# The 64-row passes of two neighbouring expert tiles done together in a vision tower kernel

## The chip, the cores and the metric

The kernel runs on the 8 cores of one Trainium2 chip. Every core works on its own sixteen images and no core talks to another. The time is that of the slowest core in microseconds (us) of device time. On each core five engines run their own instruction streams and meet through semaphores: TensorE (PE) multiplies, VectorE (DVE) and ScalarE (ACT) do elementwise work, GpSimd (POOL) does elementwise work more slowly, and SyncE (SP) issues DMAs.

## The reference

For 128 images of 224 x 224 x 3:

- patches of 16 x 16 x 3 are embedded to 196 tokens of 192 channels, with a position added;
- a layer norm and then a Mamba-2 block: one projection, a causal convolution with SiLU, a selective scan with 6 heads of 64 channels and a state of 64, a gate, an RMS norm, an output projection, a second sigmoid gate and the residual;
- a layer norm and then a mixture of experts. For each token `x` and each expert it computes `silu(x @ gate) * (x @ up) @ down`, with 192 channels in and out and 384 hidden channels. One expert is shared and three are routed; the two best of the three get a weight from a sigmoid router, and everything is added to the residual.

All inputs and outputs are 32-bit floats.

## The kernel before

A core takes its sixteen images as 8 groups of two images (392 tokens). Products that must be accurate are split: a 32-bit operand becomes a 16-bit high part and a 16-bit low part, and a product is the sum of high times high, low times high and high times low, all added up in one accumulator bank of PSUM (the memory that TensorE writes).

The experts are what the change touches. The gate and up weights of four experts with 384 hidden channels are 12 tiles of 128 hidden channels; tile `t` is step `f0` to `f11` of a group. For each tile TensorE makes a gate product and an up product of 128 x 392 (`expert`, lines 1521 to 1541). The 192 input channels are 128 and 64. The first 128 channels take three passes (lines 1535 to 1537). The last 64 channels are packed: their high and low parts stand above each other in 128 rows of `fb_hl`, so that one full pass does two products (line 1538). What is left, the low weights of these 64 channels, needs only 64 rows. So the gate's remainder is done in rows 0 to 63 of the array and the up's in rows 64 to 127, at the same time, as a pair (lines 1540 and 1541), which also closes both accumulators. A tile is thus eight full passes and one concurrent pair.

The tiles take turns on two pairs of banks, `gate_ps[t % 2]` and `up_ps[t % 2]`. When the gate is complete (`gate_full`), ScalarE makes its tanh (`expert` of ScalarE, line 759); VectorE multiplies it with the gate (`expert_gate`, line 1210, also in step `f`), and in its step `h` with the up product (`expert_hidden`, line 1219). After `h` of a tile both of its banks are free, which is counted by `fh_ready`. ScalarE and GpSimd then split the product into high and low parts (lines 766 to 770), and the steps `d00` to `d31` multiply it by the down weights (lines 1543 to 1561).

The order of all work is one list that every engine walks, taking the steps that it has a part in (`SCHEDULE`, lines 154 to 157): a prologue and an epilogue written out by hand, and between them `ORDER` (lines 81 to 88) for each turn. A turn mixes the experts of one group with the projections, convolution and scan of the groups after it. An engine does its steps strictly in that order, and a wait holds up everything behind it on its engine. Around tiles 5 to 9 the list reads:

```
f5 x0 x1 w4 cb5 conv0 soft2 w5 soft3 h5 s0 f6 soft4 z0 comb9 h6 soft5 y1 comb10 d01 soft6 f7 y2 s1 x2 s2
conv1 soft7 h7 soft8 soft9 f8 soft10 sz0 d10 oa gate ob h8 soft11 glow silu0 f9 ss z1 soft12 h9
```

On TensorE `x0` to `x2`, `z0` to `z2` are projections of five passes (lines 1287 to 1291), `y0` to `y2` the scan's products (lines 1447 and 1449), `oa` and `ob` the output projection (line 1469), `ss` a sum of squares that waits for GpSimd (line 1480), `ow0` and `ow1` the output rows (lines 1498 and 1500), `g0` and `g1` the products of lines 1410 and 1412. On VectorE `conv` is line 1006, `y` line 1087 and `w` line 1067.

Of the kernel before, what the change touches and what calls it, by code (L numbers as in the profile page):

```python
# [28 lines left out]
T = SEQS * TOKENS  # L29
# [3 lines left out]
KA, KB = 128, 64  # L33
# [186 lines left out]
def build(nc, D):  # L220
    with ExitStack() as ctx:
        def sb(name, shape, dt=F32):
            return ctx.enter_context(nc.sbuf_tensor(name, shape, dt))

        def sem(name):
            return ctx.enter_context(nc.semaphore(name))
# [4 lines left out]
        gate_ps = [ctx.enter_context(nc.psum_tensor(f"gate{b}", [128, 512], F32)) for b in range(2)]  # L231
        up_ps = [ctx.enter_context(nc.psum_tensor(f"up{b}", [128, 512], F32)) for b in range(2)]
# [18 lines left out]
        cols = sb("cols", [128, COLS])  # L251
# [3 lines left out]
        gua_hi = [sb(f"{n}a_hi", [KA, EXPERTS * FF], F16) for n in ("wg", "wu")]  # L255
        gua_lo = [sb(f"{n}a_lo", [KA, EXPERTS * FF], F16) for n in ("wg", "wu")]
        gub_hi = [sb(f"{n}b_hi", [128, EXPERTS * FF], F16) for n in ("wg", "wu")]
        gub_lo = sb("wgub_lo", [128, EXPERTS * FF], F16)
# [52 lines left out]
        fa_hi, fa_lo, fb_hl = sb("fa_hi", [KA, T], F16), sb("fa_lo", [KA, T], F16), sb("fb_hl", [128, T], F16)  # L311
        fb_up = sb("fb_up", [128, T], F16)
# [62 lines left out]
        gate_full, up_full = Count(sem("gate_full"), FTILES), Count(sem("up_full"), FTILES)  # L375
        ft_ready = Count(sem("expert_tanh"), FTILES)
        fg_ready = Count(sem("fg_ready"), FTILES)
        fh_ready = Count(sem("fh_ready"), FTILES)
# [889 lines left out]
        def _(pe):  # L1268
            M = nc.tensor.matmul
# [233 lines left out]
            def f_ready(g, u=None):  # L1503

                for part in latest(g, "t2a", "t2b", before=u):
                    pe.wait_ge(emptied.sem(part, g), emptied.at(part, g))
# [14 lines left out]
            def expert(g, t):  # L1521

                if t == FTILES:
                    return
                if t == 0:
                    f_ready(g)
                    if g == 0:
                        pe.wait_ge(piece_hi, len(pieces))
                        pe.wait_ge(piece_lo, len(pieces))
                if fh_ready.any(g, t + 1 - 2):  # L1530
                    pe.wait_ge(fh_ready.sem, fh_ready.at(g, t + 1 - 2))
                cols = slice(t * 128, (t + 1) * 128)
                out = gate_ps[t % 2][:, 0:T], up_ps[t % 2][:, 0:T]
                for w in range(2):
                    M(out[w], gua_hi[w][:, cols], fa_hi[:, :], start=True, stop=False, skip_group_check=True)  # L1535
                    M(out[w], gua_lo[w][:, cols], fa_hi[:, :], start=False, stop=False, skip_group_check=True)
                    M(out[w], gua_hi[w][:, cols], fa_lo[:, :], start=False, stop=False, skip_group_check=True)
                    M(out[w], gub_hi[w][:, cols], fb_hl[:, :], start=False, stop=False, skip_group_check=True)

                M(out[0], gub_lo[0:KB, cols], fb_hl[0:KB, :], start=False, stop=True, skip_group_check=True).then_inc(gate_full.sem, 1)  # L1540
                M(out[1], gub_lo[KB:128, cols], fb_up[KB:128, :], start=False, stop=True, skip_group_check=True).then_inc(up_full.sem, 1)

            def down(g, e, s):

                n = SEQS * e + s
                if s == 0:
                    pe.wait_ge(flo_ready.sem, flo_ready.at(g, NF * (e + 1)))
                    pe.wait_ge(fhi_ready.sem, fhi_ready.at(g, NF * (e + 1)))
                if down_free.any(g, n):
                    pe.wait_ge(down_free.sem, down_free.at(g, n))  # L1550
                for j in range(2 * s, min(2 * s + 2, late_tiles(g))):
                    m = 128 if j < FULL else RESTS
                    out = down_ps[0:m, (j % 2) * MODEL:(j % 2 + 1) * MODEL]
                    for k in range(NF):
                        w = slice((NF * e + k) * MODEL, (NF * e + k + 1) * MODEL)
                        hi, lo = (x[:, e % 2, k, j * 128:(j + 1) * 128] for x in (fh_hi, fh_lo)) if j < FULL else (
                            x[:, NF * e + k, :] for x in (resth_hi, resth_lo))
                        M(out, hi, down_hi[:, w], start=(k == 0), stop=False, skip_group_check=True)  # L1558
                        M(out, hi, down_lo[:, w], start=False, stop=False, skip_group_check=True)  # L1559
                        ins = M(out, lo, down_hi[:, w], start=False, stop=(k == NF - 1), skip_group_check=True)  # L1560
                ins.then_inc(down_full.sem, 1)
# [16 lines left out]
            for t in range(FTILES + 1):  # L1578
                steps[f"f{t}"] = lambda g, t=t: expert(g, t)
# [66 lines left out]
```

## Time and profile before

| | |
|---|---|
| time, three runs | 656.42, 659.06 and 659.06 us, median 659.06 |
| span of the profiled execution, slowest core | 649.0 us (all cores 643.1 to 649.0) |
| TensorE matmuls | busy 577.9 us, 89% |
| TensorE weight loads | busy 386.1 us, 59% |
| VectorE | busy 524.0 us, 81% |
| ScalarE | busy 361.9 us, 56% |
| GpSimd | busy 317.9 us, 49% |
| TensorE's clock | granted 0.908 of full speed on average on that core |

The span runs from the first to the last instruction of the program; the time of a run is taken around it, and the profiled execution has no time of its own beside its span. A busy share is an average over parts of the program that are limited by different things: a prologue of some 130 us that loads and splits the weights, turns of about 72 us, and an epilogue. The durations of matmuls overlap, since each one starts while the one before is still draining, so what one costs in a stream is read from the starts of two that follow each other and not from its duration.

### The profile page before, as it was taken

To read this page: it belongs to the slowest core of one execution; us is meant where nothing else is said; L and a number is where in the kernel's file an instruction comes from. 1 tells how busy PE (TensorE), PEld (TensorE's weight loads), DVE (VectorE), ACT (ScalarE), POOL (GpSimd) and SP (SyncE) were. 2 spreads that over 40 slices of the span, in tenths; PEclk is the share of its full clock that TensorE was granted. 3 is DMA by queue.
4 is the path that set the end of the run, shared out by engine and by line. 5 is a ranking of instruction groups with operands and counts; after the bars stand their busy time and mean duration, and the time that the engine had idled before them with its cause. 6 is when DMAs were issued, how large, how long until landed. Compare 5 with 4: busy or idle time off the path is not lost.

```text
span 649.0 us, 12611 instructions; the slowest of 8 cores (643.1 to 649.0 us)
## 1 busy us (share of the span) xinstructions
PE 577.9 (89%) x4437; PEld 386.1 (59%) x4437; DVE 524.0 (81%) x1249; ACT 361.9 (56%) x909; POOL 317.9 (49%) x344
## 2 busy tenths in 40 slices
PE   1857597999979999999899989999899989899996
PEld 1734364756647655865567656865586656565664
DVE  2789978879989995899779995999889776876573
ACT  2346475477645862687455763586467645662431
POOL 6564624435724773348524672348543462464342
PEclk9768578889989996999789996999999988897999
DMA  8542100000003000020002000020000000100000
GB/s 238 178 132 100 59 18 2 19 3 2 1 0 113 1 1 2 25 88 3 1 1 81 33 1 2 29 86 1 2 21 19 2 2 1 38 2 1 20 19 22
DMA packets 9734, 22.11 MB, mean 34 GB/s; under 512 B 1382, under 2 KB 4582, under 8 KB 9672
## 3 DMA queue, kind: packets, MB, share of 16 engines
q1 hardware_dynamic: 9672, 21.31, 10.4%
q8 instruction: 35, 0.57, 0.4%
q14 instruction: 27, 0.22, 0.1%
HBM read 16.49 MB, written 2.41 MB: 29 GB/s over the span
## 4 chain that ended last, share of the span: by engine, by line
PE 42%; DVE 33%; issue 10%; ACT 6%; POOL 5%; DMA 2%; SPq 1%; DVEq 0%; ACTq 0%; POOLq 0%
DVE conv L1006 7%; PE down L1558 3%; DVE cs L1033 3%; PE mix L1500 3%; PE mix L1498 3%; PE down L1560 2%; PE down L1559 2%; PE mix L1447 2%; DVE fh L1219 2%; DVE sp L965 2%; DVE wgt L1067 2%; DMA zt<-in_w 2%; POOL y L551 2%; PE gate L1540 2%; DVE ft L1210 2%
## 5 line engine op out<-in xcount | busy, mean ns | idle before, releaser
L759 ACT ACTIVATE ft<-gate 128x392 f32<-128x392 f32 x96 | 47.5, 495 | 105.8 <-PE gate L1540 104.2
L570 POOL TENSOR_TENSOR fh_lo<-fh,fh_hi 128x384 f16<-128x384 f32 x96 | 89.1, 928 | 0.0
L1006 DVE SCALAR_TENSOR_TENSOR conv<-xpad,cols,conv 128x392 f32<-128x392 f32 x96 | 77.5, 808 | 4.0 <-ACT conv L644 1.1
L568 POOL TENSOR_TENSOR resth_lo<-fh,resth_hi 128x8 f16<-128x8 f32 x96 | 29.0, 302 | 104.1 <-ACT fh_hi L767 103.6
L1210 DVE SCALAR_TENSOR_TENSOR ft<-ft,gate 128x392 f32<-128x392 f32 x96 | 53.5, 557 | 31.9 <-ACT ft L759 31.2
L1558 PE MATMUL down<-down_hi,fh_hi 128*128 128x192 f16 x288 | 72.7, 252 | 5.2 <-DVE acc L1233 2.3
L1560 PE MATMUL down<-down_hi,fh_lo 128*128 128x192 f16 x288 | 72.3, 251 | 0.0
L1559 PE MATMUL down<-down_lo,fh_hi 128*128 128x192 f16 x288 | 72.3, 251 | 0.0
L736 ACT ACTIVATE decay<-mix,ncum 98x196 f32<-98x196 f32 x96 | 40.7, 424 | 26.2 <-PE mix L1432 24.6
L1219 DVE TENSOR_TENSOR fh<-ft,up 128x392 f32<-128x392 f32 x96 | 53.2, 554 | 0.8
L767 ACT ACTIVATE fh_hi<-fh 128x384 f16<-128x384 f32 x96 | 49.2, 513 | 0.0
L1316 PE MATMUL mix<-tok_hi,pat_hi 128*98 128x192 f16 x192 | 36.7, 256 | 13.3 <-ACT pat_hi L596 13.2
L1067 DVE SCALAR_TENSOR_TENSOR wgt<-decay,gm 98x588 f32<-98x588 f32 x48 | 41.0, 855 | 1.8 <-ACT decay L737 1.5
L539 POOL TENSOR_TENSOR y<-y,zs 128x392 f32<-128x392 f32 x24 | 27.4, 1143 | 30.7 <-DVE y L1087 30.3
L511 POOL TENSOR_TENSOR pat_lo<-patches,pat_hi 128x1176 f16<-128x1176 f32 x15 | 38.7, 2597 | 6.8 <-ACT pat_hi L596 6.7
L1233 DVE SCALAR_TENSOR_TENSOR acc<-down,comb,acc 128x192 f32<-128x192 f32 (+1 forms) x75 | 28.6, 411 | 14.7 <-PE down L1560 14.1
L1447 PE MATMUL mix<-wgt,xdt 98*64 98x196 f32 x192 | 39.4, 351 | 0.0
L522 POOL TENSOR_TENSOR base<-base,h 98x768 f32<-98x768 f32 x8 | 15.2, 1897 | 45.3 <-ACT base L660 45.2
L1558 PEld LDWEIGHTS down<-down_hi,fh_hi 128*128 128x128 f16 x288 | 28.6, 99 | 13.5 <-issue 5.8
L1316 PE MATMUL mix<-tok_lo,pat_hi 128*98 128x192 f16 x192 | 36.6, 256 | 0.0
L1535 PE MATMUL gate<-fa_hi,wga_hi 128*128 128x392 f16 x96 | 33.7, 351 | 3.1 <-DVE fh L1219 2.7
L561 POOL TENSOR_TENSOR roots<-roots_in,power 98x4 f32<-98x4 f32 x8 | 8.4, 1045 | 55.2 <-DVE roots_in L1143 55.2
(294 smaller groups left out, 1899.5 us busy)
## 6 DMA issues: line engine op xcount, KB each, us to landing
patches<-in_patches SPq DMA_DIRECT2D x16, 588.0 KB, 6.2
out<-acc SPq DMA_DIRECT2D x8, 288.0 KB, 2.1
ft<-in_experts_gate SPq DMA_DIRECT2D x2, 384.0 KB, 4.4
fh<-in_experts_up SPq DMA_DIRECT2D x2, 384.0 KB, 3.9
acc<-h SPq DMA_DIRECT2D x8, 73.5 KB
conv<-in_tok_w SPq DMA_DIRECT2D x1, 576.0 KB, 5.9
zb<-in_w SPq DMA_DIRECT2D x1, 547.0 KB, 10.1
zt<-in_w SPq DMA_DIRECT2D x1, 547.0 KB, 11.9
```

Source lines behind the costliest of these rows:

```text
L570: gp.tensor_tensor(fh_lo[:, e % 2, k, :], fh[:, (t - 1) % 2, 0:MAIN], fh_hi[:, e % 2, k, :], ALU.subtract).then_inc(flo_ready.sem, 1)
L759: A(ft[:, t % 2, :], gate_ps[t % 2][:, 0:T], ACT.Tanh, scale=0.5).then_inc(ft_ready.sem, 1)
L767: A(fh_hi[:, e % 2, k, :], fh[:, (t - 1) % 2, 0:MAIN], ACT.Copy).then_inc(fhi_ready.sem, 1)
L1006: ins = V.scalar_tensor_tensor(out, xpad[:, k, :, tap:tap + TOKENS], col["conv_w"][:, TAPS * k + tap:TAPS * k + tap + 1], out, ALU.mult, A ...
L1067: V.scalar_tensor_tensor(wgt[:, h, :, :].rearrange("p s n -> p (s n)"), decay[:, h % 2, :, :].rearrange("p s n -> p (s n)"), 1.0, gm[:, :, ...
L1210: V.scalar_tensor_tensor(ft[:, t % 2, :], ft[:, t % 2, :], 1.0, gate_ps[t % 2][:, 0:T], ALU.add, ALU.mult).then_inc(fg_ready.sem, 1)
L1219: V.tensor_tensor(fh[:, t % 2, :], ft[:, t % 2, :], up_ps[t % 2][:, 0:T], ALU.mult).then_inc(fh_ready.sem, 1)
L1316: M(out, hi[:, k, j * H:(j + 1) * H], w[:, k * MODEL:(k + 1) * MODEL], start=first, stop=False, skip_group_check=True)
L1447: M(mix(u, g)[rows, t0:t0 + TOKENS], xdt[:, 2 * s, cols], wgt[:, head, s, 0:TOKENS], start=(s == 0), stop=False, skip_group_check=True)
L1558: M(out, hi, down_hi[:, w], start=(k == 0), stop=False, skip_group_check=True)
L1559: M(out, hi, down_lo[:, w], start=False, stop=False, skip_group_check=True)
L1560: ins = M(out, lo, down_hi[:, w], start=False, stop=(k == NF - 1), skip_group_check=True)
```

## The change

The 64-row passes of an odd tile move into the step of the even tile before it. An even step does its eight passes and its pair as before; then it waits until the odd tile's banks are free, and starts the odd tile's two accumulators with the odd tile's pair. An odd step no longer waits and does only its eight passes, which add to what the pair has left; the last gate pass signals that the gate is complete, the last up pass that the up product is.

```diff
-                if fh_ready.any(g, t + 1 - 2):
+                if t % 2 == 0 and fh_ready.any(g, t + 1 - 2):
                     pe.wait_ge(fh_ready.sem, fh_ready.at(g, t + 1 - 2))
                 cols = slice(t * 128, (t + 1) * 128)
                 out = gate_ps[t % 2][:, 0:T], up_ps[t % 2][:, 0:T]
-                for w in range(2):
-                    M(out[w], gua_hi[w][:, cols], fa_hi[:, :], start=True, stop=False, skip_group_check=True)
+                for w, full_sem in ((0, gate_full.sem), (1, up_full.sem)):
+                    M(out[w], gua_hi[w][:, cols], fa_hi[:, :], start=(t % 2 == 0), stop=False, skip_group_check=True)
                     M(out[w], gua_lo[w][:, cols], fa_hi[:, :], start=False, stop=False, skip_group_check=True)
                     M(out[w], gua_hi[w][:, cols], fa_lo[:, :], start=False, stop=False, skip_group_check=True)
-                    M(out[w], gub_hi[w][:, cols], fb_hl[:, :], start=False, stop=False, skip_group_check=True)
+                    ins = M(out[w], gub_hi[w][:, cols], fb_hl[:, :], start=False, stop=(t % 2 == 1), skip_group_check=True)
+                    if t % 2 == 1:
+                        ins.then_inc(full_sem, 1)
+                if t % 2 == 1:
+                    return
 
                 M(out[0], gub_lo[0:KB, cols], fb_hl[0:KB, :], start=False, stop=True, skip_group_check=True).then_inc(gate_full.sem, 1)
                 M(out[1], gub_lo[KB:128, cols], fb_up[KB:128, :], start=False, stop=True, skip_group_check=True).then_inc(up_full.sem, 1)
+
+                if fh_ready.any(g, t + 2 - 2):
+                    pe.wait_ge(fh_ready.sem, fh_ready.at(g, t + 2 - 2))
+                cols = slice((t + 1) * 128, (t + 2) * 128)
+                M(gate_ps[(t + 1) % 2][:, 0:T], gub_lo[0:KB, cols], fb_hl[0:KB, :], start=True, stop=False, skip_group_check=True)
+                M(up_ps[(t + 1) % 2][:, 0:T], gub_lo[KB:128, cols], fb_up[KB:128, :], start=True, stop=False, skip_group_check=True)
```

## Rows read from the trace of the kernel before

**Rows 1.** The page's chain that ended last, its shares by engine.
```profile
PE 42%; DVE 33%; issue 10%; ACT 6%; POOL 5%; DMA 2%; SPq 1%; DVEq 0%; ACTq 0%; POOLq 0%
```

**Rows 2.** Stretches: bounds, length, busy us of each engine, clock, DMA share, GB/s.
```profile
347.80:420.16 72.36, 69.42 (x545) 46.54 (x544) 61.12 (x154) 44.06 (x112) 37.13 (x39) 0.93 0.08 27
420.16:488.07 67.91, 64.95 (x545) 44.05 (x544) 61.08 (x154) 44.19 (x112) 37.11 (x39) 1.00 0.09 28
...
389.40:399.50 10.10, 10.10 (x47) 6.20 (x48) 4.90 (x14) 1.54 (x3) 1.56 (x2) 0.50 0.01 2
```

**Rows 3.** VectorE's timeline, h5 to h7: start, us, line, tiles, [idle before].
```profile
374.08 0.55 DVE L1219 TENSOR_TENSOR fh<-ft,up 128x392 f32<-128x392 f32 x1
...
376.41 0.61 DVE L1087 SCALAR_TENSOR_TENSOR y<-xs,dhalf,mix 128x392 f32<-128x392 f32 x1
...
378.07 0.55 DVE L1210 SCALAR_TENSOR_TENSOR ft<-ft,gate 128x392 f32<-128x392 f32 x1
378.54 0.61 DVE L1087 SCALAR_TENSOR_TENSOR y<-xs,dhalf,mix 128x392 f32<-128x392 f32 x1
...
382.95 0.55 DVE L1219 TENSOR_TENSOR fh<-ft,up 128x392 f32<-128x392 f32 x1
```

**Rows 4.** TensorE's timeline, end of f6 to ss, the first of each step.
```profile
370.42 0.33 PE L1538 MATMUL up<-fb_hl,wub_hi 128*128 128x392 f16 x1
370.69 0.34 PE L1540 MATMUL gate<-fb_hl,wgub_lo 64*128 64x392 f16 x1
...
370.96 0.34 PE L1287 MATMUL mix<-xa_hi,w1a_hi 128*128 128x392 f16 x1
...
373.70 0.26 PE L1558 MATMUL down<-down_hi,fh_hi 128*128 128x192 f16 x1
...
374.69 0.34 PE L1535 MATMUL gate<-fa_hi,wga_hi 128*128 128x392 f16 x1
...
376.40 0.55 PE L1447 MATMUL mix<-wgt,xdt 98*64 98x196 f32 x2
...
378.11 0.34 PE L1287 MATMUL mix<-xa_hi,w1a_hi 128*128 128x392 f16 x1
...
379.14 0.34 PE L1535 MATMUL gate<-fa_hi,wga_hi 128*128 128x392 f16 x1
...
380.58 0.34 PE L1540 MATMUL gate<-fb_hl,wgub_lo 64*128 64x392 f16 x1
...
380.85 0.26 PE L1558 MATMUL down<-down_hi,fh_hi 128*128 128x192 f16 x1
...
383.09 0.33 PE L1469 MATMUL mix<-y_hi,outw_hi 128*128 128x392 f16 x1 [0.58 <-issue]
...
385.55 0.34 PE L1535 MATMUL gate<-fa_hi,wga_hi 128*128 128x392 f16 x1
...
388.97 1.20 PE L1480 MATMUL mix<-ones,y 128*98 128x1 f32 x8 [1.64 <-POOL y L551]
```

**Rows 5.** TensorE's timeline, from the pair of f2 into g1.
```profile
354.63 0.34 PE L1541 MATMUL up<-fb_up,wgub_lo 64*128 64x392 f16 x1
354.80 0.49 PE L1410 MATMUL mix<-cs,bs 64*98 64x196 f32 x2
```

**Rows 6.** Line 1540, weight loads: ns min/median/max, first and last start, forms.
```profile
L1540 PEld LDWEIGHTS gate<-fb_hl,wgub_lo x96: 92/93/102, 132.2 to 637.2; 64*128 64x128 f16 x96
```

**Rows 7.** TensorE's timeline, two 64-row passes of the output rows, full clock.
```profile
463.57 0.24 PE L1500 MATMUL mix<-outw_lo,gated_hi 64*98 64x192 f16 x1
463.65 0.24 PE L1500 MATMUL mix<-outw_hi,gated_lo 64*98 64x192 f16 x1
```

**Rows 8.** VectorE's waits: for whom, us in total, times, longest.
```profile
DVE ft L1210 <- ACT ft L759: 31.2, 30, 1.8
```

**Rows 9.** Timeline of group 5: the pair of f6 and h5.
```profile
510.95 0.34 PE L1540 MATMUL gate<-fb_hl,wgub_lo 64*128 64x392 f16 x1
...
512.85 0.56 DVE L1219 TENSOR_TENSOR fh<-ft,up 128x392 f32<-128x392 f32 x1
```

## The prediction

> **What bounds the kernel now.** I read the chain of waits first: TensorE holds 42% of it and VectorE 33%, so neither bounds alone [rows 1]. Then the table of stretches: a regular turn (one group's projection beside its neighbour's experts) takes 72.36 us with TensorE busy 69.42 and VectorE 61.12, and the next turn, with the same instructions, 67.91 [rows 2]. The difference is the third row: a stretch of 10 us at granted clock 0.50 (1.2 GHz), which the 67.91 us turn lacks.
>
> Where the change lies needs the timeline, one turn (expert tiles of group 3) step by step. I write f6 for the tensor step of tile 6 and h5 for VectorE's product that frees the banks of tile 5. Between f6 and the sum of squares VectorE is closed up: h5 starts at 374.08, y1 at 376.41, f7 at 378.07, y2 at 378.54, h7 at 382.95, with no idle time noted before any [rows 3]. TensorE is ahead of it: it ends f6 with its pair at 370.69 and f8 with its pair at 380.58, and goes straight on to z0, y1 and d01, or to d10 [rows 4]. Only later does TensorE hold the path: from 388.97, after 1.64 us of waiting for GpSimd's sum of squares [rows 4].
>
> **What the change removes.** A pair of 64-row passes costs more than a pass: from the last 128-row pass to the pair 0.27 us (370.42 to 370.69) and from the pair to the next 128-row pass 0.27 (370.69 to 370.96), where one pass after another of the same kind takes 0.17 [rows 4]. So entering and leaving cost 0.10 each. It is the change of rows that costs: from a pair into a product that also has 64 rows it takes 0.17 [rows 5]. The change lets 48 of 96 pairs [rows 6] follow another pair: 48 x 0.20 = 9.4 us of TensorE at most. For the second pair I take 0.17 (nearest row [rows 5]); up to 0.27 if nothing is saved, which keeps the sum's saving between 0 and 9.4.
>
> In the rows a 64-row pass follows another 64-row pass after 0.08 us (463.57 to 463.65), the streaming time of its 192 columns, so its weights were loaded under the pass before [rows 7]. The Trainium skill, "TensorE: Matmul & The Clock Gate", Part 3 (The mechanism), says that a weight load overlaps running matmuls only where the row groups differ. By that rule the second pair, in the same row groups, would show its load of 93 ns [rows 6], and 48 x 0.093 = 4.5 us of the saving would go. The row decides; the forecast uses neither.
>
> Odd tiles also signal their gate half after four passes: earlier by four up passes, the entry and the pair, some 0.9 us. VectorE waits 31.2 us in all for the gate's tanh, in 30 places [rows 8]; that is the upper bound of this gain. But before f5 to f9 of the regular turn VectorE comes late by itself, so I count it only at the end of the program: the last tiles, where VectorE does wait, give -1.5 (bounds -3 and 0).
>
> **What it adds.** The wait for the odd banks moves from the start of f(t+1) to the inside of f(t): an even step now stops until h(t-1) is done. Queued behind are all tensor steps between f(t) and f(t+1). No DMA is issued in these steps; SP's stores and moves wait on counts that only shift along. In the same two timelines h(t-1) is long done at t = 0 and 10, just done at t = 4, and at t = 2 some 0.3 us late, where VectorE is closed up and doesn't need TensorE's next step sooner: nothing for these four. At 6 and 8 it is late:
>
> - f6: the second pair could go at 370.86, but h5 ends at 374.08 + 0.55 = 374.63 [rows 3]. TensorE stands 3.8 us. The old f7 shows the release: it starts at 374.69, right on h5 [rows 4]. Second pair 374.69, z0 at 374.96, z0 and y1 take 2.74 (370.96 to 373.70), so y1 is full at about 377.75 where VectorE wants it at 376.41. Nine d01 products of 192 columns at 0.083 (0.08 in [rows 7]) bring f7 to 378.46 (before 374.69).
> - f7 is eight passes, 1.34 us (379.14 to 380.58 less the entry), so y2 starts at 379.80, takes 1.71 (376.40 to 378.11), full at 381.58. VectorE took y2 at 378.54: 3.04 later. f7's gate is not what ends last: its tanh lets VectorE start f7 at about 379.85, after which VectorE idles for y2.
> - From y2 to h7 VectorE is closed up, so h7 ends 3.04 later, 386.54 instead of 383.50 [rows 3].
> - x2 (1.03) and f8 (1.44) bring f8's first pair to 383.98; the second waits for h7 until 386.60, 2.4 us. Then leaving 0.27, d10 18 x 0.083 = 1.5, the output projections 2.46 (383.09 to 385.55) and f9's eight passes 1.34: the sum of squares at 392.17, before 388.97 [rows 4]. Of the delay the old wait of 1.64 for GpSimd hides part; GpSimd itself, 3.04 later, is done at about 391.95 and no longer last. Net +3.2.
> - After that TensorE holds the path, and f10/f11 save their 0.2: **+3.0 a turn**. Bounds: 0 (all hidden) and 6.2 (both stalls in full).
>
> **Sum.** Groups 1 to 4 have this turn alike: 4 x 3.0 = 12.0. In group 5 h5 ends at 513.41, 2.46 after the pair at 510.95 instead of 3.94 [rows 9], and the old f7 had slack; 1.3 us less arrives: +1.7. Groups 0 and 6 run in the hand-ordered prologue and epilogue, with some even steps late in the same way and with idle time after them: +2 and +1, estimates between 0 and the regular 3.0. The end -1.5. Together +15.2. The profiled execution spans 649.0; the median of 659.06 is 10.06 more, taken as unchanged time around the span (fastest run: 7.4 more). 659.06 + 15.2 = **674.3 us**.
>
> **Rivals.**
>
> 1. *Clock lost.* TensorE now stands 3.8 and 2.4 us in a turn where it stood 0.6 and 1.6. For it: the 10 us at 0.50 begin right after the 1.64 us wait [rows 2, 4]. Against: the next turn has the same wait and no such stretch. Price: a full stretch on TensorE's path 72.36 - 67.91 = 4.45 a turn, one of a third of it about 1.7: five turns give 8.5 to 22, 683 to 696. The Trainium skill says, in "TensorE: Matmul & The Clock Gate" (HAM oscillation), that pauses between bursts of matmuls bring the array back to the low clock; by that rule this rival is likely in every turn.
> 2. *Clock given back (not slower).* The low stretch falls on the out-rows and f10, where TensorE holds the path. The wait of 1.64 ahead of it disappears. If the low stretch goes with it and the new pauses bring none in its place, four turns (groups 1, 2, 3, 5) gain 4.45: 674.3 - 17.8 = 656.5. It decides from three such turns on. Against: the new pauses are longer than the old.
> 3. *No stall (faster).* If the earlier odd gates pull h5 and h7 forward by 3.8 and 2.7 us, all 9.4 us come through: 649.7. Against: VectorE is busy, not waiting, ahead of both [rows 3].
> 4. *Half.* VectorE's late y1 and y2 are made up by its idle time in the out-rows, so only about 1 us a turn stays: 659 + 5 + 3 - 1.5, about 665.
>
> **Chances.** Forecast 0.55 (668 to 682), rival 1 0.22, rival 2 0.10, rival 3 0.07, rival 4 0.06. The range leaves out most of rival 3 and the worst of rival 1: 656 to 692. About 0.5% is what a measurement of this kernel can tell from no change. Slower: 0.55 + 0.22 + 0.06 = 0.83. Rival 2 lies on the edge, 0.06 to same and 0.04 to faster; faster with rival 3: 0.11.
>
> **What would show it.** Right: the first odd 64-row pass of tiles 7 and 9 shows an idle time of some 3.8 and 2.4 us released by VectorE's h step; the second pair of f4 follows after 0.17; VectorE has new waits for y1 and y2; the wait of the sum of squares for GpSimd is gone; regular turns last about 75 us at like clock. Wrong: h5 and h7 ahead of the pairs, a turn shorter than 70 us with a full clock where the low stretch was, or low stretches in f7 to f9 that cost more than the waits.

## The result and the profile after

The changed kernel takes 676.9 us (676.89 and 676.99) beside 658.1 us for the kernel before on the same chip: the ratio is 1.0288 with a 95% interval of 1.0225 to 1.0351. It is slower by 18.8 us, 2.9%. Two further executions of the changed kernel, at 701.4 and 716.1 us, had one die at a lower granted clock than the other; they and their like are left out of every number here.

In the chain that ended last TensorE now holds 48% where it held 42% [rows 1], and GpSimd, 5% of it before, has all but left it:

```profile
PE 48%; DVE 33%; issue 9%; ACT 4%; DMA 2%; SPq 1%; POOL 1%; DVEq 0%; POOLq 0%; ACTq 0%
```

The table of stretches (columns as in [rows 2]) has a regular turn, the stretch after f6's pause, the stretch from f8's pause to the end of d11, just before f10, and the turn of group 5:

```profile
364.52:439.66 75.14, 66.83 (x546) 45.82 (x544) 62.98 (x154) 44.23 (x112) 35.66 (x39) 0.95 0.08 26
...
392.50:399.20 6.70, 6.66 (x31) 4.25 (x32) 2.49 (x7) 1.75 (x5) 2.07 (x4) 0.51 0.00 0
407.90:418.50 10.60, 10.60 (x99) 7.49 (x100) 8.76 (x24) 5.05 (x12) 5.77 (x7) 1.00 0.01 2
...
514.76:578.67 63.91, 58.85 (x470) 38.85 (x468) 52.03 (x145) 39.88 (x105) 26.44 (x35) 0.97 0.02 5
```

Before, a regular turn took either 72.4 us or 67.9 us, with or without ten microseconds at half clock on the output rows [rows 2]. Now every one takes 75.1 us. It still has a stretch at half clock, but a shorter one and in another place: 6.7 us at 0.51 (1.2 GHz) over z0, y1 and d01, right after TensorE has stood in f6. The place of the old stretch, the sum of squares and what follows it, runs at 1.00. Group 5 is different: f6's pause is shorter there (2.18 us) and no low stretch follows it, but one follows f8's pause, which is as long as in the regular turns:

```profile
551.79 0.34 PE L1550 MATMUL gate<-fb_hl,wgub_lo 64*128 64x392 f16 x1 [2.31 <-DVE fh L1219]
```

```profile
552.70:556.00 3.30, 3.30 (x19) 2.34 (x17) 1.13 (x3) 0.95 (x3) 3.22 (x4) 0.50 0.03 5
```

What TensorE does from f6 to ss, by its timeline (start, duration, line, tiles, idle time before in brackets); it answers to [rows 4]:

```profile
388.61 0.34 PE L1544 MATMUL gate<-fb_hl,wgub_lo 64*128 64x392 f16 x1
...
392.54 0.51 PE L1550 MATMUL gate<-fb_hl,wgub_lo 64*128 64x392 f16 x1 [3.59 <-DVE fh L1219]
...
392.98 0.51 PE L1287 MATMUL mix<-xa_hi,w1a_hi 128*128 128x392 f16 x1
...
394.84 0.91 PE L1447 MATMUL mix<-wgt,xdt 98*64 98x196 f32 x2
...
398.03 0.34 PE L1568 MATMUL down<-down_hi,fh_hi 128*128 128x192 f16 x1
...
402.41 0.34 PE L1287 MATMUL mix<-xa_hi,w1a_hi 128*128 128x392 f16 x1
...
404.89 0.34 PE L1544 MATMUL gate<-fb_hl,wgub_lo 64*128 64x392 f16 x1
...
407.54 0.34 PE L1550 MATMUL gate<-fb_hl,wgub_lo 64*128 64x392 f16 x1 [2.31 <-DVE fh L1219]
...
413.11 0.77 PE L1480 MATMUL mix<-ones,y 128*98 128x1 f32 x8
```

Line 1544 is the pair that closes the even tile, line 1550 the pair that opens the odd one. The second pair of f6 stands 3.59 us for h5, that of f8 2.31 us for h7. The sum of squares (line 1480) has no idle time in front of it any more, where it had 1.64 us. After the pause the matmul that lasts 0.34 us elsewhere lasts 0.51, and y1 takes 398.03 - 394.84 = 3.2 us where it took 1.7 (like y2 in [rows 4]).

VectorE's timeline of the same stretch answers to [rows 3]:

```profile
391.93 0.56 DVE L1219 TENSOR_TENSOR fh<-ft,up 128x392 f32<-128x392 f32 x1
...
398.14 0.62 DVE L1087 SCALAR_TENSOR_TENSOR y<-xs,dhalf,mix 128x392 f32<-128x392 f32 x1 [3.81 <-PE mix L1449]
...
400.68 0.56 DVE L1210 SCALAR_TENSOR_TENSOR ft<-ft,gate 128x392 f32<-128x392 f32 x1 [0.74 <-ACT ft L759]
...
402.52 0.62 DVE L1087 SCALAR_TENSOR_TENSOR y<-xs,dhalf,mix 128x392 f32<-128x392 f32 x1 [1.28 <-PE mix L1449]
...
406.93 0.55 DVE L1219 TENSOR_TENSOR fh<-ft,up 128x392 f32<-128x392 f32 x1
```

VectorE, closed up here before, now idles 3.81 us for y1 and 1.28 for y2. Over the whole program, by the view of waits (who waits for whom: us in total, times, longest):

```profile
PE gate L1550 <- DVE fh L1219: 41.1, 23, 3.7
...
DVE y L1087 <- PE mix L1449: 32.5, 18, 3.8
...
DVE ft L1210 <- ACT ft L759: 20.5, 24, 2.2
```

The first two are the change's own: 41.1 us of TensorE and, for the same work queued behind it, 32.5 us of VectorE, which stood 4.1 us for it before. VectorE's waits for the gate's tanh fell from 31.2 us [rows 8] to 20.5.

Where nothing holds the second pair, as in f10, the joint passes do what they should (TensorE's timeline, matmuls and weight loads):

```profile
419.97 0.34 PE L1544 MATMUL gate<-fb_hl,wgub_lo 64*128 64x392 f16 x1
419.98 0.10 PEld L1550 LDWEIGHTS gate<-fb_hl,wgub_lo 64*128 64x128 f16 x1
420.14 0.33 PE L1550 MATMUL gate<-fb_hl,wgub_lo 64*128 64x392 f16 x1
420.40 0.34 PE L1287 MATMUL mix<-xa_hi,w1a_hi 128*128 128x392 f16 x1
```

More than one microsecond of the turn is lost ahead of f6, in an instruction that the change doesn't touch. All eight executions of VectorE's line 946, a small step of the softplus, in the kernel before and then in the changed one (ns min/median/max, first and last start):

```profile
L946 DVE TENSOR_SCALAR sp<-dt_raw x8: 165/172/172, 47.1 to 504.0; 98x24 f32<-98x24 f32 x8
```

```profile
L946 DVE TENSOR_SCALAR sp<-dt_raw x8: 165/1287/2403, 48.1 to 530.6; 98x24 f32<-98x24 f32 x8
```

and the place in the timeline, GpSimd and VectorE, again before and then after:

```profile
363.69 0.17 DVE L946 TENSOR_SCALAR sp<-dt_raw 98x24 f32<-98x24 f32 x1
363.71 5.43 POOL L511 TENSOR_TENSOR pat_lo<-patches,pat_hi 128x1176 f16<-128x1176 f32 x2 [1.51 <-ACT pat_hi L596]
...
364.85 1.34 DVE L955 TENSOR_SCALAR sp<-sp 98x24 f32<-98x24 f32 x1 [0.98 <-ACT sp L723]
```

```profile
380.34 4.81 POOL L511 TENSOR_TENSOR pat_lo<-patches,pat_hi 128x1176 f16<-128x1176 f32 x2 [1.51 <-ACT pat_hi L596]
380.41 2.40 DVE L946 TENSOR_SCALAR sp<-dt_raw 98x24 f32<-98x24 f32 x1
382.92 2.27 DVE L955 TENSOR_SCALAR sp<-sp 98x24 f32<-98x24 f32 x1
```

Before, line 946 started 0.02 us ahead of GpSimd's line 511. Now it starts 0.07 us behind it and takes 2.40 us, half of GpSimd's 4.81 for two operations; line 955 takes 2.27, to the end of the second. Before, only line 955 was long (1.34). I call this the collision of lines 946 and 511. In the median of the cores h5 of group 3 starts 27.41 us after f0, before 26.27.

### The turns side by side

From the first matmul of f0 of one group to that of the next, in us; the median over the eight cores of each profiled execution. The last column is from f0 of group 7 to the end. Groups 1 to 4 are the regular turns.

| kernel | to f0 | 0 | 1 | 2 | 3 | 4 | 5 | 6 | 7 to end |
|---|---|---|---|---|---|---|---|---|---|
| before | 130.4 | 74.6 | 72.4 | 67.9 | 72.4 | 67.9 | 64.9 | 53.2 | 42.1 |
| after | 132.4 | 79.1 | 75.1 | 75.1 | 75.1 | 75.1 | 63.9 | 55.7 | 40.7 |
| waits alone | 132.1 | 76.5 | 75.7 | 75.4 | 75.3 | 75.7 | 64.7 | 54.1 | 44.5 |
| unwaited pairs | 131.9 | 74.6 | 72.1 | 72.2 | 68.0 | 70.3 | 64.4 | 51.2 | 40.8 |
| after, early h | 132.0 | 78.3 | 72.2 | 72.2 | 73.8 | 72.3 | 64.7 | 56.6 | 40.7 |
| before, early h | 131.8 | 75.7 | 72.6 | 73.3 | 72.6 | 72.6 | 65.2 | 53.3 | 42.6 |
| f6 alone | 131.1 | 75.0 | 76.8 | 78.7 | 78.7 | 77.8 | 65.6 | 52.4 | 42.1 |
| f8 alone | 132.2 | 75.7 | 69.4 | 68.6 | 67.9 | 67.9 | 61.9 | 52.4 | 42.2 |
| after, pauses filled | 130.3 | 78.7 | 72.1 | 72.2 | 72.1 | 72.1 | 62.2 | 55.7 | 40.7 |
| before, filled | 130.6 | 76.3 | 67.9 | 67.9 | 67.9 | 67.9 | 60.4 | 52.3 | 42.1 |
| pairs by odd steps | 132.4 | 75.2 | 72.5 | 68.0 | 68.0 | 72.6 | 65.0 | 55.3 | 44.3 |
| pairs but f2, f6 | 131.8 | 76.1 | 69.4 | 69.2 | 67.8 | 67.8 | 61.6 | 51.2 | 40.7 |
| the same, filled | 131.6 | 74.5 | 67.7 | 67.8 | 67.8 | 67.8 | 59.9 | 51.2 | 40.8 |
| unwaited, filled | 130.6 | 76.6 | 67.6 | 67.7 | 67.7 | 67.7 | 59.8 | 51.0 | 40.7 |

In the kernel before each core has its own mixture of 72.4 and 67.9. The time of a run goes by the slowest core. In the profiled execution that core has three of its four regular turns at 72.4 and spans 649.0 us at a mean clock of 0.908; in the timed runs of before the slowest core spans 650 to 659 us, nearly always at 0.89 to 0.90. That points to more low stretches there; their turns themselves were not seen.

### The profile page after: what moved, and what is told of

It reads as the page before. It is cut to its first block, busy times and chain, and to the rows that moved or that the text cites. A ratio compares the mean times of both kernels' runs of the same rounds, so it can differ in the third digit from the quotient of the medians.

```text
span 675.1 us, 12611 instructions; the slowest of 8 cores (665.1 to 675.1 us)
## 1 busy us (share of the span) xinstructions
PE 571.6 (85%) x4437; PEld 389.7 (58%) x4437; DVE 531.0 (79%) x1249; ACT 363.7 (54%) x909; POOL 309.1 (46%) x344
## 4 chain that ended last, share of the span: by engine, by line
PE 48%; DVE 33%; issue 9%; ACT 4%; DMA 2%; SPq 1%; POOL 1%; DVEq 0%; POOLq 0%; ACTq 0%
DVE conv L1006 8%; PE mix L1447 4%; PE down L1568 4%; PE down L1570 3%; PE down L1569 3%; PE mix L1469 3%; DVE fh L1219 3%; DVE cs L1033 3%; PE mix L1449 2%; DMA zt<-in_w 2%; PE mix L1500 2%; PE mix L1498 2%; DVE stats L894 2%; PE gate L1550 2%; DVE xdt L1055 2%
## 5 line engine op out<-in xcount | busy, mean ns | idle before, releaser
L1210 DVE SCALAR_TENSOR_TENSOR ft<-ft,gate 128x392 f32<-128x392 f32 x96 | 53.4, 556 | 20.9 <-ACT ft L759 20.5
L1219 DVE TENSOR_TENSOR fh<-ft,up 128x392 f32<-128x392 f32 x96 | 53.2, 554 | 0.9
L1550 PE MATMUL gate<-fb_hl,wgub_lo 64*128 64x392 f16 x48 | 17.0, 354 | 41.1 <-DVE fh L1219 41.1
L1447 PE MATMUL mix<-wgt,xdt 98*64 98x196 f32 x192 | 45.5, 399 | 0.0
L1067 DVE SCALAR_TENSOR_TENSOR wgt<-decay,gm 98x588 f32<-98x588 f32 x48 | 41.1, 855 | 2.2 <-ACT decay L737 1.9
L1087 DVE SCALAR_TENSOR_TENSOR y<-xs,dhalf,mix 128x392 f32<-128x392 f32 x24 | 14.9, 620 | 32.5 <-PE mix L1449 32.5
L511 POOL TENSOR_TENSOR pat_lo<-patches,pat_hi 128x1176 f16<-128x1176 f32 x15 | 36.3, 2439 | 7.3 <-ACT pat_hi L596 7.2
L766 ACT ACTIVATE resth_hi<-fh 128x8 f16<-128x8 f32 x96 | 19.7, 205 | 32.6 <-DVE fh L1219 30.5
L522 POOL TENSOR_TENSOR base<-base,h 98x768 f32<-98x768 f32 x8 | 15.2, 1896 | 46.7 <-ACT base L660 46.6
```

The lines of the kernel that those rows point to most:

```text
L1067: V.scalar_tensor_tensor(wgt[:, h, :, :].rearrange("p s n -> p (s n)"), decay[:, h % 2, :, :].rearrange("p s n -> p (s n)"), 1.0, gm[:, :, ...
L1210: V.scalar_tensor_tensor(ft[:, t % 2, :], ft[:, t % 2, :], 1.0, gate_ps[t % 2][:, 0:T], ALU.add, ALU.mult).then_inc(fg_ready.sem, 1)
L1219: V.tensor_tensor(fh[:, t % 2, :], ft[:, t % 2, :], up_ps[t % 2][:, 0:T], ALU.mult).then_inc(fh_ready.sem, 1)
L1447: M(mix(u, g)[rows, t0:t0 + TOKENS], xdt[:, 2 * s, cols], wgt[:, head, s, 0:TOKENS], start=(s == 0), stop=False, skip_group_check=True)
```

## The experiments

The theory after the result: the added waits, and not the passes, cost the time; f6's does it, by holding z0 and y1 back from VectorE; and TensorE's clock gives part of it back at the output rows and takes part at y1. The rivals: the joint passes themselves are dear, f8's wait counts as much as f6's, or the clock has no part in it.

**The waits without the joint passes.** The kernel before, with a wait after the closing pair and nothing moved:

```diff
                 M(out[1], gub_lo[KB:128, cols], ...).then_inc(up_full.sem, 1)
+                if t % 2 == 0 and fh_ready.any(g, t):
+                    pe.wait_ge(fh_ready.sem, fh_ready.at(g, t))
```

> Kernel before with the new waits alone (every even tile step ends by waiting for the h step of the tile before); all passes stay where they were. Waits theory: the loss is all in the stalls of f6 and f8, so it stays: ratio to before 1.028 to 1.035 (676 to 681 us), a little above the changed kernel because nothing is saved; VectorE waits for y1 and y2 some 30 us in all. Passes theory (opening an accumulator by 64-row passes, or four such passes together, is what costs): ratio 0.998 to 1.005.

Measured: 1.0372 (1.0355 to 1.0389), a little above what was expected. The waits alone cost more than the whole change. Its waits, in the view of waits:

```profile
PE mix L1287 <- DVE fh L1219: 18.9, 7, 3.6
...
PE down L1561 <- DVE fh L1219: 14.7, 7, 2.3
...
DVE y L1087 <- PE mix L1449: 24.5, 17, 3.4
```

z0 (line 1287) and d10 (line 1561) stand for the h step just as the second pairs of f6 and f8 do. So the passes are worth some 0.8% (1.0372 to 1.0288, with intervals that just keep apart), about 5.5 us of the 9.4 that the step costs allow, in part at the end, where the last column falls from 44.5 to 40.7.

**The joint passes without the waits.** A function says which steps open the next tile; the others stay as in the kernel before. Here only those whose odd banks are free by then:

```diff
+            def opens_next(g, t):
+                return t % 2 == 0 and (g == 7 or (0 < g < 6 and t in (0, 4, 10)))
...
-                if t % 2 == 0 and fh_ready.any(g, t + 1 - 2):
+                opened = t > 0 and opens_next(g, t - 1)
+                if not opened and fh_ready.any(g, t + 1 - 2):
```

> The changed kernel with the joint passes only where the odd banks are free in time: tiles 0, 4 and 10 of groups 1 to 5 and all tiles of group 7. Waits theory: no stall is left, 21 joint pairs save 0.2 us each, of which only those on TensorE's path count (f10/f11 of five turns, the end): ratio 0.994 to 1.000 (653 to 657 us). Passes theory: 21 of 48 joint pairs, so about 0.44 of the loss: ratio 1.012.

Measured: 0.9910 (0.9879 to 0.9942), faster by 0.9%, a little more than expected. That the passes are dear is ruled out. The regular turns are still mixed, 67.9 or 72, as before.

**f6 alone and f8 alone.** The same function with one step of groups 1 to 5 each:

```diff
-                return t % 2 == 0 and (g == 7 or (0 < g < 6 and t in (0, 4, 10)))
+                return 0 < g < 6 and t == 6
```

> The kernel before with the joint passes of tiles 6 and 7 alone, in groups 1 to 5. Prediction's chain: TensorE stands 3.8 us at f6, VectorE takes y2 and ends h7 3.0 us later, and the sum of squares then waits for GpSimd as before but 3.0 us later: with the low-clock stretch that f6's pause brings a turn of about 75 us, the whole loss of the regular turns: ratio 1.012 to 1.022. If both stalls count alike (f6 3.8, f8 2.4), 0.6 of the loss: 1.008 to 1.012. If the clock alone counts, see the filled run.

> The kernel before with the joint passes of tiles 8 and 9 alone, in groups 1 to 5. Prediction's chain: TensorE stands 2.8 us at f8, but 0.6 us of waiting ahead of the output projection, the four passes' 0.36 us less in f9 and 1.6 us of waiting ahead of the sum of squares take nearly all of it: 0 to 0.3 us a turn at like clock, ratio 0.998 to 1.004, and where the old low stretch moves off the output rows less, 0.990. If both stalls count alike: 1.006 to 1.010.

Measured: f6 alone 1.0452 (1.0415 to 1.0490), f8 alone 0.9789 (0.9757 to 0.9822). Of f6 the direction was as expected; both lie further from 1 than was said. f6 alone, a stretch and its waits:

```profile
288.93:367.68 78.75, 72.53 (x546) 48.27 (x544) 60.76 (x154) 44.00 (x112) 37.23 (x39) 0.89 0.07 23
```

```profile
PE gate L1556 <- DVE fh L1219: 16.9, 5, 3.7
...
PE mix L1480 <- POOL y L551: 8.5, 6, 1.7
...
DVE y L1087 <- PE mix L1449: 27.1, 15, 3.8
```

f8 alone, two regular turns and its waits:

```profile
277.88:345.80 67.92, 64.57 (x546) 44.17 (x545) 61.32 (x154) 44.34 (x112) 36.25 (x39) 1.00 0.08 27
345.80:416.65 70.85, 67.49 (x546) 45.85 (x544) 61.33 (x154) 44.35 (x112) 36.23 (x39) 0.95 0.09 28
```

```profile
PE gate L1556 <- DVE fh L1219: 12.9, 5, 2.6
...
PE mix L1480 <- POOL y L551: 0.3, 1, 0.3
```

The two waits are of one kind and opposite in effect. With f6 alone TensorE stands 3.7 us, VectorE stands for y1, and the sum of squares still waits for GpSimd, so that most turns have the low clock twice (0.89) and take 78.7 us. With f8 alone TensorE stands 2.6 us in front of d10, which nobody is waiting for: that is the time that it stood before at the sum of squares, spent earlier. The wait for GpSimd falls from 8.5 us to 0.3, and the 10 us at half clock behind it are gone from every regular turn; that is the gain. f8's own pause brings a shorter low stretch in 13 of the 32 regular turns of the eight cores (69.2 to 70.9 us; the second line above is the longest), and the other 19 take 67.9 or 68.0.

**VectorE's h steps earlier.** Two steps of the list are moved, so that h5 and h7 are done ahead of f6 and f8; once in the changed kernel, once in the kernel before as a control:

```diff
-    ... f5 x0 x1 w4 cb5 conv0 soft2 w5 soft3 h5 s0 f6 ... f7 y2 s1 x2 s2 conv1 soft7 h7
+    ... f5 h5 x0 x1 w4 cb5 conv0 soft2 w5 soft3 s0 f6 ... f7 y2 h7 s1 x2 s2 conv1 soft7
```

> The changed kernel with VectorE's h5 moved right behind f5 and h7 behind y2 in the order of the regular turns (groups 1 to 5). Waits theory: the waits of f6 and f8 are over before the pair ends, a regular turn falls from 75.1 to 67.5 to 72.4 us (with or without a low-clock stretch); the stalls of groups 0 and 6 stay (+4.5, +2.5) and the end keeps -1.4: ratio 0.995 to 1.010 (654 to 664 us). Passes theory: moving two VectorE steps changes nothing: ratio 1.025 to 1.030. Clock theory (the loss is the low-clock stretch, whatever brings it): a low stretch and a ratio above 1.015 stay although the pauses are gone.

> The kernel before with the same two VectorE steps moved, as the control. Waits theory: the old f7 and f9 wait for h5 and h7 hardly at all, so the move is worth little: ratio 0.993 to 1.003. If the move by itself gains what the run with the changed kernel gains (2% or more), that run says nothing on the waits.

Measured: 1.0200 (1.0180 to 1.0220) in the changed kernel and 1.0167 (1.0131 to 1.0203) in the kernel before. Both expectations missed, because the reorder itself is dear. The first lies where the clock theory had put it, above 1.015, but the control, which has no added wait, lies there as well. In the control:

```profile
PE mix L1480 <- POOL y L551: 12.5, 7, 2.3
```

The h steps push VectorE's y steps back, GpSimd gets its squares later, TensorE waits longer for it (2.3 us at most, before 1.6), and nearly all regular turns take the low clock: 72.6 to 73.3 in the median. Against this control the change costs 1.0200 / 1.0167 = 1.003, which the two intervals cannot tell from nothing, and the medians of its regular turns are about the same (72.2 to 73.8). But these medians mix low stretches of different lengths. Two turns at like clock, the changed kernel first, then the control (both of core 0):

```profile
283.34:355.51 72.17, 66.86 (x546) 45.69 (x545) 62.28 (x154) 43.68 (x112) 36.20 (x39) 0.95 0.08 25
```

```profile
353.06:424.15 71.09, 67.74 (x546) 45.86 (x545) 60.36 (x154) 43.74 (x112) 36.73 (x39) 0.95 0.08 28
```

With longer low stretches it is 73.7 against 72.6 (0.93) and 75.1 against 74.0 (0.91): +1.1 us each time. The second pairs of f6 and f8 no longer wait in these turns, that of f2 still does (0.45 us), and line 946 still takes 2.40 us in the changed kernel and 0.17 in the control. So the lateness of h5 and h7 carries the regular turns' loss but for 1.1 us, which goes with the collision. Groups 0 and 6 keep their loss (+2.6 and +3.3 in the table), less 1.9 at the end.

**The pauses filled.** The changed kernel with products that nobody reads in the pauses of f6 (32 of 128 columns) and f8 (20), ahead of the wait, in a part of a bank that is free:

```diff
+                if 0 < g < 6 and t in (6, 8):
+                    pe.wait_ge(down_free.sem, down_free.at(g, {6: 1, 8: 2}[t]))
+                    for _ in range({6: 32, 8: 20}[t]):
+                        M(down_ps[:, 384:512], gub_hi[0][:, cols], fb_hl[:, 0:128], start=True, stop=True, ...)
                 if fh_ready.any(g, t + 2 - 2):
```

> The changed kernel with products nobody reads, into unused columns of the down bank, in the pauses of f6 (32 of 128 columns) and f8 (20) in groups 1 to 5; they take 2 to 3 us and 1.2 to 2 us, less than the pauses. Clock theory for a part of the loss: the pauses bring a low-clock stretch over y1 that costs 3.1 us a turn; filled, TensorE stays at full clock there and the turn falls from 75.1 to 71 to 72 us: ratio 1.010 to 1.018. Waits only (the clock has no part): the turn stays at 75 us or a little above: ratio 1.027 to 1.032.

Measured: 1.0120 (1.0085 to 1.0154), as expected. A regular turn:

```profile
282.32:354.48 72.16, 66.98 (x597) 47.12 (x596) 63.41 (x154) 44.22 (x112) 35.70 (x39) 1.00 0.08 27
```

At full clock throughout the turn takes 72.1 us instead of 75.1. This splits the change's loss: 72.1 - 67.9 = 4.2 us are the waits and what follows from them, 75.1 - 72.1 = 3.0 are the clock. f6 alone bears it out: in four of its turns the stretch behind the sum of squares is absent and the one behind f6 is as long as here, and they take 73.8 to 74.1 us, 1.1 less than 75.1, without the collision of lines 946 and 511.

**The old pause filled.** The kernel before, with 20 such products ahead of the sum of squares in groups 1 to 6:

```diff
+                if 0 < g < 7:
+                    pe.wait_ge(down_free.sem, down_free.at(g - 1, 3))
+                    for _ in range(20):
+                        M(down_ps[:, 384:512], gub_hi[0][:, 0:128], fb_hl[:, 0:128], start=True, stop=True, ...)
                 pe.wait_ge(sqsum_ready.sem, sqsum_ready.at(g, 1))
```

> The kernel before, no pass moved, with 20 products of 128 columns that nobody reads (unused columns of the down bank) in TensorE's wait of 1.64 us ahead of the sum of squares, groups 1 to 6. Clock theory (the low-clock stretch over the output rows comes from that wait, and the run with tiles 8 and 9 alone gained because its longer f9 path closed the wait): a regular turn of 67.9 us on every core instead of 67.9 or 72.4: ratio 0.970 to 0.985. Rival (that gain came from the joint passes themselves, or TensorE's clock follows something else): ratio 0.998 to 1.004.

Measured: 0.9745 (0.9718 to 0.9773). Two neighbouring turns:

```profile
275.56:343.42 67.86, 66.13 (x566) 45.17 (x564) 61.03 (x154) 44.20 (x112) 37.14 (x39) 1.00 0.09 28
343.42:411.30 67.88, 66.14 (x566) 45.19 (x565) 61.06 (x154) 44.19 (x112) 37.16 (x39) 1.00 0.08 27
```

Every regular turn runs at full clock, and all but one take 67.9 us. Twenty products whose result is thrown away, and whose work is all extra, make the kernel 2.5% faster. That the clock has no part is ruled out. The one other turn, group 3 of core 5, takes 69.07 us at full clock, and it has the collision by chance:

```profile
344.48:413.55 69.07, 66.20 (x566) 45.11 (x564) 63.09 (x154) 44.20 (x112) 36.55 (x39) 1.00 0.08 27
```

```profile
360.40 2.43 DVE L946 TENSOR_SCALAR sp<-dt_raw 98x24 f32<-98x24 f32 x1
```

GpSimd's line 511 starts at 360.38, 0.02 us ahead, and h5 comes 27.48 us after f0. So the collision alone, in a kernel without an added wait, costs 1.2 us of a turn.

**Pairs that an odd step opens** (`t % 2 == 1 and t < FTILES - 1`), so that the waits fall into f1, f3, f5, f7 and f9:

> The joint passes with the other parity: an odd tile's step closes it and opens the even tile after it (1 and 2, 3 and 4, ... 9 and 10; tiles 0 and 11 alone). The wait is then for h(t-1) at odd t, which in the old trace came 0.5 to 1 us after the pair at t = 1, 3 and 5 of the regular turns and before it at 7 and 9. Waits theory: stalls under 1 us beside closed-up VectorE, and f10, on TensorE's path, loses a pair's 0.36 us (more at low clock): a turn of 67.3 to 72.0 us, ratio 0.988 to 1.000. Passes theory (the joint passes cost by themselves): 5 of 6 pairs, ratio 1.02 to 1.03.

Measured: 1.0037 (1.0015 to 1.0059), a little outside what was expected. The regular turns are mixed again (72.5, 68.0, 68.0, 72.6) and, clock for clock, hardly longer or shorter than before, but for three turns of 74.8 to 74.9 that have the collision; groups 6 and 7 are longer (55.3 and 44.3).

**All pairs but those of f2 and f6, and fills.** From these, three versions: the pairs of t = 0, 4, 8 and 10 in groups 1 to 5 and all in group 7; the same with 20 unread products in f8's pause; and the unwaited pairs (0, 4, 10, group 7) with the 20 products ahead of the sum of squares.

```diff
-                return 0 < g < 6 and t == 8
+                return t in (0, 2, 4, 6, 8, 10) if g == 7 else 0 < g < 6 and t in (0, 4, 8, 10)
```

> The joint passes everywhere in groups 1 to 5 but at tiles 2 and 6, and at all tiles of group 7; groups 0 and 6 as before. Waits and clock theory: the gains of the run with tiles 8 and 9 alone (0.979) and of the run with the unwaited pairs (0.991) add up: turns of 67.6 us, end 40.7 us, ratio 0.965 to 0.975 (633 to 641 us). Rival (the two gain in the same place): 0.976 to 0.982.

> The same with 20 unread products in the pause of f8. Clock theory: the stretches of 3.4 us at low clock that f8's pause still brings in some turns go as well: 0 to 1 us a turn better than without them, ratio 0.960 to 0.975. If the products delay what is behind them: 1 to 2 us a turn worse.

> The unwaited pairs (tiles 0, 4 and 10 of groups 1 to 5, all of group 7) with 20 unread products ahead of the sum of squares, so no stall of f8 at all. Clock theory: turns of 67.6 us as with the pair of tiles 8 and 9, ratio 0.965 to 0.975. If the joint passes of tiles 8 and 9 gain something beyond the clock, this is slower than those by more than 0.5%.

Measured: 0.9751 (0.9725 to 0.9776), 0.9650 (0.9623 to 0.9677) and 0.9670 (0.9638 to 0.9702); the first lies at the very edge of what was expected, the others inside. The second, 635.2 us, beats both kernels; the third, which has no pair of tiles 8 and 9, can't be told from it, so no gain of that pair beyond the clock is seen. A turn of the first and one of the second:

```profile
278.53:349.23 70.70, 66.98 (x545) 45.85 (x544) 61.33 (x154) 44.33 (x112) 36.19 (x39) 0.95 0.08 26
```

```profile
274.31:342.10 67.79, 65.30 (x566) 45.32 (x565) 61.33 (x154) 44.31 (x112) 36.19 (x39) 1.00 0.08 28
```

With f2 and f6 left out the change is a gain. In the first, f8's pause is followed by a low stretch in 15 of the 32 regular turns, as in the line above; with the pause filled, in none. Line 946 takes 0.17 us again in all eight executions of the first kernel, and h5 of group 3 starts 26.19 us after f0. What the joint passes save in a regular turn hardly shows, as VectorE limits it there (67.8 beside 67.9): of the 1% by which the second beats the filled kernel before (0.9650 to 0.9745), 1.3 us stand at the end (40.8 beside 42.1), where the pairs are joint. The rest stands in group 6 (51.2 beside 52.3) and group 0 (74.5 beside 76.3), which hold no joint pair in this kernel and differ as much from core to core in the kernel before (52.4 to 53.9 and 73.1 to 76.5); that the passes gain it is not shown.

## Why the prediction was right, and where it was not

It gave 674.3 us, slower, and 676.9 was measured. By its steps:

- **Stalls in f6 and f8.** Expected 3.8 us for h5 and 2.4 for h7; measured 3.59 and 2.31 in the regular turns. At t = 0, 4 and 10 none.
- **The stall at t = 2** was expected as 0.3 us and hidden, and measured as 0.45. It is not hidden; here a step failed that the prediction had closed with "nothing". In the median of the cores and the turns of groups 2 to 4 the two engines meet like this, from f0: before, line 946 at 15.89 and line 511 at 15.91; with the pairs of t = 0, 4, 8 and 10, 15.81 and 15.83; with all pairs, 15.89 and 15.83. VectorE comes 0.08 us later than with the four pairs, falls behind GpSimd, and stands in two operations, lines 946 and 955, instead of in 955 alone. The kernels with a wait in f2 show it (changed, early h, pauses filled, and waits alone, where line 945 in front of it is the first to be caught); those without one keep the old order but for single turns. What the collision costs is shown, 1.2 us by the chance case above; that the wait in f2 brings it about is argued from which kernels have it, as f2 alone was not tried.
- **What is queued behind them.** y1, y2 and h7 late, the sum of squares no longer waiting for GpSimd: all seen. VectorE's wait for y2 was expected as 1.26 (3.04 less 1.34 for y1 and 0.44 for f7's tanh) and is 1.28. Its wait for y1 was expected as 1.34 and is 3.81. This step failed too: z0 and y1 were priced with their old durations, 2.74 us, and ran at half clock: the leaving of the pair takes 0.44 instead of 0.27 (392.54 to 392.98), z0 1.86 instead of 1.03 (392.98 to 394.84) and y1 3.2 instead of 1.7, 2.5 us more in all.
- **The second pair** follows after 0.17, as taken [rows 5]. Its weights are loaded from 419.98, 0.01 us after the first pair's start, so the load lies under the first pair. The Trainium skill's rule in "TensorE: Matmul & The Clock Gate", Part 3 (The mechanism), that a load overlaps only where the row groups differ, did not decide here: the row groups are the same, and the measurement goes against it. The same section of the Trainium skill also lets a load go ahead into the background weight buffer; the trace shows the overlap, and not which buffer took it. The sum needed neither. (48 x 0.20 is 9.6 and not the 9.4 of the bound; only rival 3 rests on it.)
- **+3.0 a regular turn.** Measured 75.1 - 72.4 = +2.7 against a turn of before with the low clock. The size is right and its parts are not. The filled kernel shows +4.2 at full clock. Of these 1.1 (27.41 - 26.27) are the collision of lines 946 and 511 ahead of f6, which the prediction had not; the two kernels with h5 and h7 moved give the same 1.1 and the chance case 1.2. 3.1 remain for the waits, as it had worked out. Then the clock takes 3.0 at y1, and the 4.45 of the old stretch are given back: 4.2 + 3.0 - 4.45 = 2.75.
- **f8's stall** was put on the path as a part of the +3.0. By itself it gains, as f8 alone shows: it takes over the pause at the sum of squares, which had brought the old low stretch, and costs only the shorter stretches that sometimes follow it. The loss is f6's.
- **Rivals 1 and 2** were held apart, the clock lost or the clock given back, with 0.22 and 0.10. Both came true in every regular turn: 3.0 us taken, and 4.45 given back where the old stretch had been. For rival 1 the low stretch at 0.51 follows f6's pause and is gone when the pause is filled. The Trainium skill says in "TensorE: Matmul & The Clock Gate" (HAM oscillation) that pauses between bursts bring the low clock back; the trace agrees for f6's pause of 3.59 us and not for every pause: f8's, 2.31 us long, is followed by 1.00 in the regular turns (407.90 to 418.50) and by 0.50 in group 5 (552.70 to 556.00). For rival 2, the old stretch went with the wait of the sum of squares, as the filled kernel before shows from the other side.
- **Group 5** was priced at +1.7 and got shorter, 64.9 to 63.9. Its sign was wrong: with f8 alone the same group takes 61.9 and with the old pause filled 60.4, so here too a low stretch was given back that the prediction had not counted in its sum; only the short one behind f8's pause came in its place.
- **Groups 0 and 6** were estimated at +2 and +1 and cost +4.5 and +2.5. The waits alone make +1.9 and +0.9 of it. In group 0 the second pairs of f4, f6, f8 and f10 stand 1.66, 0.85, 2.71 and 1.60 us on the slowest core, in group 6 those of f4 and f10 2.08 and 1.15. Where the rest comes from was not tried by itself.
- **The end**: -1.5 expected, 42.1 - 40.7 = 1.4 measured.
- **The base.** 10.06 us were taken as unchanged time around the span. In the timed runs it is about 2 (676.99 - 675.1 = 1.9). The profiled execution of before was a short one: by the clocks (0.908 beside 0.89 to 0.90) its slowest core has fewer low stretches than those of the timed runs. The span thus grew from 649.0 to 675.1, by 26.1 and not 15.2. The 659.06 to which the sum was added already held those stretches, so the time came out all the same. Against a core with all four turns at 72.4 the terms are 4 x 2.7 + 4.5 - 1.0 + 2.5 - 1.4 = 15.4; the median of the first stretch adds 2.0, which differs as much from core to core (128.8 to 132.7 before). Together 17.4, where the runs differ by 18.8.

So the main mechanism was right, the stalls of f6 and f8 and what stands behind them; the step for t = 2, the price of z0 and y1 and the sign of group 5 were not. That the total lies within 3 us is in part luck: a collision that was not foreseen and two clock effects of opposite sign come to +2.7 where the waits alone were to give +3.0, and the base was right as a time and wrong as an explanation.

## What to carry to other kernels

Before work is gathered into one step to save switches, look at each place whether what the added wait needs is ready there, and at who stands behind the waiting step: a pause of 3.7 us cost 4.5% in front of work that VectorE was about to need (f6), about half of it by the low clock behind the pause; one of 2.6 us in front of work that nobody wanted yet (f8) cost nothing at full clock, and gained 2.1% because it took the place of another pause with a longer low stretch behind it. Where TensorE has to wait, read the granted clock of the stretch behind the wait, and price what stands there at that clock. And where the times of one kernel come in two lengths per turn, count the turns of each length before a profiled span is set beside a timed run.

## What was not expected of the hardware

- A pause of 1.64 us of TensorE, ahead of a sum of squares made of products of one column, had been costing 4.45 us in a turn: 10 us at 0.50 followed it in some turns and not in others. Twenty unread products of 128 columns in that pause took it away in every regular turn (0.9745). Nor does the length of a pause alone tell what follows: f8's 2.31 us in the changed kernel are followed by full clock in groups 1 to 4 and by 3.3 us at 0.50 in group 5.
- A VectorE operation of 98 x 24 takes 0.17 us when it starts first and 2.40 us when it starts just behind a GpSimd operation. The Trainium skill, "SBUF — State Buffer" (Who interferes with whom), says that VectorE, in operations that use both of its port pairs (`tensor_scalar`, as here, can be one), shares one pair with GpSimd, that whoever issues first has it for the whole instruction, and that the other stands until then. The trace agrees: VectorE first by 0.02 us, 0.17 us; GpSimd first by 0.07 us, and VectorE ends 0.07 us after half of GpSimd's 4.81 (382.81 against 382.75). So a shift of 0.08 us between two engines costs over one microsecond of the turn (69.07 beside 67.86 us in the filled kernel before).
